# Step sizes of a selective scan: one half computed some slots sooner, a subtraction on GpSimd, the second half's sum in the next walk

### What is the reference?

```python
h = layernorm(x) * (1 + ca) + sa
x = x + ga * attn(h)                  # attn: the scan below, inner width 96, 16 states
h = layernorm(x) * (1 + cb) + sb
x = x + gb * ffn(h)                   # shared expert + top-1 of 8 routed experts

# inside attn, u = silu(conv3(in_proj(layernorm(h)))), per batch and position:
dbc   = u @ x_proj_W.T                # delta_r (6), B (16), C (16)
delta = softplus(delta_r @ dt_proj_W.T + dt_proj_b) * 0.001
state = exp(delta * A) * state + delta * B * u
y     = sum_n(state * C) + u * D_param
```

### What does the change do?

For chunks 1 to 3, Abs and Exp of half 0 run on ACT several slots sooner (slot 11 in place of 16; in the first walk 16 in place of 18), its Relu one slot after, and VectorE's 1 + e for it in slot 13 (18 in the first walk). Half 1 keeps its slots, or nearly. The subtraction of the correction goes from VectorE to POOL (`ease`), which makes it straight on the Relu's result, ahead of the sum with the logarithm. VectorE sums half 0 at the end of the walk and half 1 in slot 1 of the chunk's own walk, with its product in slot 2; before, only the first chunk did so. The Lns keep their slot but stand first in ACT's part for the next chunk.

```diff
-ABS, LOG_IN, LOG, STEP, STEP_U = ({0: a, 1: b, 2: b} for a, b in ((18, 16), (19, 17), (20, 18), (21, 19), (21, 20)))
+ABS = {0: (16, 18), 1: (11, 16), 2: (11, 16)}
+MAX = {0: (17, 18), 1: (12, 16), 2: (12, 16)}
+LOG_IN = {0: (18, 19), 1: (13, 17), 2: (13, 17)}
+EASE = {0: (19, 20), 1: (14, 18), 2: (14, 18)}
+LOG, STEP, STEP_U = ({0: a, 1: b, 2: b} for a, b in ((20, 18), (21, 19), (22, 20)))
@@ gpsimd
+            def ease(n, X):
+                gp.wait_ge(S["mx"], n * 2 + X + 1)
+                gp.wait_ge(S["wl"], n * 2 + X + 1)
+                nc.gpsimd.tensor_tensor(dl(n, X), dl(n, X), et[:, X, :], ALU.subtract).then_inc(S["ds"], 1)
...
             roots_x(2)
+            ease(0, 0)
...
+                if c == 0 and j == 0:
+                    ease(0, 1)
+                if n is not None:
+                    for X in range(2):
+                        if j == EASE[c][X]:
+                            ease(n, X)
@@ scalar
             def step_abs(n, X):
                 act.wait_ge(S["pv"], n * ITEMS + (I_D0, I_D1)[X] + 1)
+                if n >= 1:
+                    act.wait_ge(S["dlt"], (n - 1) * 2 + X + 1)
...
-            def step_size(n):
-                for X in range(2):
-                    step_abs(n, X)
-                for X in range(2):
-                    step_max(n, X)
-                for X in range(2):
-                    step_exp(n, X)
...
             def pro_slot(c, n, j):
+                if j == LOG[c]:
+                    logs(n)
...
-                if j == ABS[c]:
-                    step_size(n)
-                if j == LOG[c]:
-                    logs(n)
+                for X in range(2):
+                    if j == ABS[c][X]:
+                        step_abs(n, X)
+                        step_exp(n, X)
+                    if j == MAX[c][X]:
+                        step_max(n, X)
@@ vector
-            def log_in(n):
+            def log_in(n, X):
                 v.wait_ge(S["bs"], n + 1)
-                for X in range(2):
-                    v.wait_ge(S["ex"], n * 2 + X + 1)
-                    ch.link(V.tensor_scalar(cv[:, X, :], et[:, X, :], 1.0, None, ALU.add))
-                    V.scalar_tensor_tensor(et[:, X, :], cv[:, X, :], -1.0, et[:, X, :], ALU.add, ALU.subtract) \
-                        .then_inc(S["wl"], 1)
+                v.wait_ge(S["ex"], n * 2 + X + 1)
+                ch.link(V.tensor_scalar(cv[:, X, :], et[:, X, :], 1.0, None, ALU.add))
+                V.scalar_tensor_tensor(et[:, X, :], cv[:, X, :], -1.0, et[:, X, :], ALU.add, ALU.subtract) \
+                    .then_inc(S["wl"], 1)
 
             def step_sum(n, X):
-                v.wait_ge(S["mx"], n * 2 + X + 1)
+                v.wait_ge(S["ds"], n * 2 + X + 1)
                 v.wait_ge(S["sp"], n * 2 + X + 1)
-                ch.link(V.tensor_tensor(dl(n, X), dl(n, X), cv[:, X, :], ALU.add))
-                V.tensor_tensor(dl(n, X), dl(n, X), et[:, X, :], ALU.subtract).then_inc(S["dlt"], 1)
+                V.tensor_tensor(dl(n, X), dl(n, X), cv[:, X, :], ALU.add).then_inc(S["dlt"], 1)
...
             def pro_slot(c, n, j):
-                if j == LOG_IN[c]:
-                    log_in(n)
                 for X in range(2):
-                    if j == STEP[c]:
-                        step_sum(n, X)
-                    if j == STEP_U[c]:
-                        step_u(n, X)
-                if c == 0 and j == STEP_X1:
-                    step_sum(0, 1)
-                if c == 0 and j == STEP_X1 + 1:
-                    step_u(0, 1)
+                    if j == LOG_IN[c][X]:
+                        log_in(n, X)
+                if j == STEP[c]:
+                    step_sum(n, 0)
+                if j == STEP_U[c]:
+                    step_u(n, 0)
...
                 if scanned(c):
                     scan_tile(c, j)
+                    if j == STEP_X1:
+                        step_sum(c, 1)
+                    if j == STEP_X1 + 1:
+                        step_u(c, 1)
```

More of the change, by code:

```diff
@@ L1182, in _ @@
             ch.link(V.tensor_tensor(wrp[:, 1, :, :], wrT[:, :, :], wrp[:, 0, :, :], ALU.subtract))
-            log_in(0)
+            log_in(0, 0)
+            log_in(0, 1)
             v.wait_ge(S["mev"], 2)
```

### What does the profiler show before the change?

The page is one execution under the profiler, slowest core; times in us unless marked ns, Lnnn a source line. Parts: engine busy times, 40 slices in busy tenths (PEclk is TensorE's granted clock), DMA queues, the critical chain, the costliest instruction groups (busy, mean ns, idle before and its releaser), DMA issues.

```text
span 730.5 us, 11091 instructions
## 1 busy us (share of the span) xinstructions
PE 599.8 (82%) x3232; PEld 351.3 (48%) x3232; DVE 553.3 (76%) x1099; ACT 336.9 (46%) x706; POOL 430.9 (59%) x436
## 2 busy tenths in 40 slices
PE   3775668866867689995889889899789999999994
PEld 1532434433322244542445445566456666666662
DVE  5878998787877878889898987657936666666663
ACT  0348547676436565466544544364123333333330
POOL 1274786546996568985567765340057666666622
PEclk9998879998997899998899999999889999999998
DMA  7803223214656345453675558934033232222310
GB/s 218 218 0 101 76 59 99 79 57 127 186 178 205 101 144 153 151 190 117 209 251 161 161 179 286 429 156 144 30 101 102 84 84 85 71 87 89 87 34 9
DMA packets 58189, 96.75 MB, mean 132 GB/s; under 512 B 12009, under 2 KB 29684, under 8 KB 57013
## 3 DMA queue, kind: packets, MB, share of 16 engines
q1 hardware_dynamic: 49300, 80.27, 34.4%
q0 software_dynamic: 5616, 14.43, 6.8%
q10 hardware_dynamic: 3216, 1.35, 0.8%
HBM read 70.58 MB, written 26.35 MB: 133 GB/s over the span
## 4 chain that ended last, share of the span: by engine, by line
PE 52%; DVE 24%; issue 9%; POOL 6%; ACT 5%; DMA 2%; SPq 0%; DVEq 0%; POOLq 0%; ACTq 0%
PE PS L1669 9%; PE PS L1670 9%; PE PS L1671 9%; DVE WR L1219 5%; PE PS L1612 5%; DVE PS L1212 4%; PE PS L1676 3%; POOL WR L585 3%; PE PS L1555 2%; PE PS L1655 2%; PE PS L1603 2%; PE PS L1565 1%; PE PS L1513 1%; PE PS L1547 1%; PE PS L1662 1%
## 5 line engine op out<-in xcount | busy, mean ns | idle before, releaser
L585 POOL TENSOR_TENSOR WR<-WR 128x512 f32<-128x512 f32 x96 | 125.5, 1309 | 68.6 <-DVE WR L1219 65.6
L1219 DVE TENSOR_TENSOR_SCAN WR<-WR,PS 128x512 f32<-128x512 f32 x96 | 122.9, 1280 | 9.0 <-issue 4.6
L1612 PE MATMUL PS<-WR,CST 128*128 128x512 f32 x192 | 110.7, 660 | 3.3 <-POOL WR L585 3.3
L1603 PE MATMUL PS<-WR 96*128 96x512 bf16 x96 | 39.7, 415 | 63.0 <-DVE WR L1219 61.5
L834 ACT ACTIVATE WR<-H,WR 128x512 f32<-128x512 f32 x96 | 68.8, 717 | 34.0 <-DVE WR L1219 33.6
L1485 DVE TENSOR_TENSOR av<-sg,PS 128x512 f32<-128x512 f32 x39 | 26.8, 687 | 65.4 <-ACT sg L1000 65.4
L633 POOL DMA_INDIRECT H<-xs,idin x39 | 39.6, 1015 | 58.9 <-DVEq L1394 47.4
L650 POOL DMA_INDIRECT out<-yb,idout x39 | 39.3, 1009 | 52.2 <-DVE yb L1499 38.9
L1212 DVE TENSOR_TENSOR PS<-H,PS 128x512 f32<-128x512 f32 x96 | 65.7, 685 | 0.1
L1000 ACT ACTIVATE sg<-PS 128x512 f32<-128x512 f32 x39 | 23.3, 597 | 86.4 <-PE PS L1671 86.4
L1669 PE MATMUL PS<-WR,hT 128*128 x156 | 59.6, 382 | 0.0
(11 more groups left out here) (258 smaller groups left out, 1531.0 us busy)
## 6 DMA issues: line engine op xcount, KB each, us to landing
WR<-crows SPq DMA_DIRECT2D x64, 192.0 KB, 3.3
WR<-wsp SPq DMA_DIRECT2D x8, 1536.0 KB, 15.6
WR<-crows SPq DMA_DIRECT2D x64, 128.0 KB, 3.3
WR<-in_L_ffn_gate_up_proj SPq DMA_DIRECT2D x32, 256.0 KB, 3.3
wsp<-yb SPq DMA_DIRECT2D x24, 256.0 KB, 2.1
wsp<-WR SPq DMA_DIRECT2D x24, 256.0 KB, 2.1
WR<-crows SPq DMA_DIRECT2D x64, 64.0 KB, 3.6
WR<-in_L_ffn_down_proj SPq DMA_DIRECT2D x16, 256.0 KB, 3.0
```

Source lines behind the costliest of these rows:

```text
L585: nc.gpsimd.tensor_tensor(g[:, k % 2, :], hs[:, k % NH, :], cs[:, k % NCS, :], ALU.mult).then_inc(S["g"], 1)
L1219: V.tensor_tensor_scan(hs[:, k % NH, :], dA[:, k % 2, :], PS[:, i % 2, :], state[:, i:i + 1], ALU.mult, ALU.add).then_inc(S["sc"], 1)
L1603: T.matmul(PS[:, i % 2, :], sel[0:SR, i, :], parts(c, SR), start=True, stop=True) \
L1612: T.matmul(PS[:, 3, :], ident, g[:, (c * NTILE + i) % 2, :], start=(i in (0, NA)), stop=(i in (NA - 1, NTILE - 1))).then_inc(S["y"], 1)
```

### What were the times without the change?

| what | value |
|---|---|
| median of 3 runs | 733.49 us (732.55 to 734.06) |
| profiled execution | 732.33 us, span 730.5 us |
| PE matmul busy | 599.8 us (82%) |
| DVE busy | 553.3 us (76%) |
| POOL busy | 430.9 us (59%) |
| ACT busy | 336.9 us (46%) |
| chain that ended last | PE 52%, DVE 24%, issue 9%, POOL 6%, ACT 5%, DMA 2% |
| mean granted clock of PE | 0.939 |

### Faster or slower?

Faster: a run takes 1.5% less time than it did.

The changed kernel took 722.85 us (median of four runs, 720.82 to 727.44) where the kernel before took 733.75 us (732.55 to 734.06). The ratio is 0.9847, 95% interval 0.9811 to 0.9884: 1.5% faster.

The account below looks back on a forecast made before the run. VectorE was taken to set the pace at the ends of the first three walks. Of about 10 us relief, 4 us was counted, plus perhaps a few tenths from the Lns, giving 729.3 us, range 725.0 to 733.6 us.

Parts of the forecast that it names:

- only four tenths of the relief would reach the end: Ends of the first three walks: of about 10 us taken off VectorE, 4 us was counted, the rest lost in waits.
- VectorE's relief: At each of three walk boundaries, VectorE is relieved of some 3 to 3.7 us net, about 10 us in all.
- the Lns standing first: Lns put first in their slot near the walk ends: may give a few tenths of a microsecond more.
- work that is only moved: ScalarE's work for the next chunk's step sizes: only moved to other slots, with no cost booked.
- POOL's subtraction in slot 14, ahead of the expert's input, would delay TensorE: Slot 14: TensorE's first transposes come about 1.3 us later; with the relief all lost in TensorE waits, 735.5 us.

### Why the direction was right and the size was not

The scan of a chunk is a walk of 24 slots with one scan tile each. Near the end of each of the first three walks the next chunk's step sizes are made, in two halves of 128x512, half 0 and half 1: VectorE computes 1 + e, ACT (ScalarE) the two Lns of it, and VectorE the sums and products. A boundary is this place, up to the first slots of the next walk.

**The main cause is VectorE's shorter stretch of work at the boundary between two walks, and most of it came through.** The subtraction on POOL and half 1's sum and product in its own walk, with the rest of the change put back, took 726.24 us against 733.61 us, ratio 0.9887 (0.9852 to 0.9922). That is 8.3 us by the ratio (7.4 us between the medians), where the whole change has 11.2 us by its ratio 0.9847. The subtraction alone gave 0.9924, the later half 1 alone 0.9951. At the third boundary the interval from the scan of slot 19 to that of slot 21 fell from 13.39 to 7.78 us, and the operations that left it add up to 5.63 us. So the prediction had the mechanism right, and its direction was no luck.

**The step that failed first: only four tenths of the relief would reach the end.** The prediction had summed VectorE's relief to about 10 us and cut it to 4 us, because VectorE waits 3.06 us for TensorE's router product near the end of the second walk, and time won ahead of such a wait is lost in it. The pair of edits delivered about eight tenths of the 10 us. At the third boundary VectorE had no wait for TensorE between slots 19 and 21 in either kernel, so there was none for the gain to fall into. At the second boundary the loss did come about. These are two waits of the changed kernel there:

```profile
239.11 0.17 DVE L1269 COPY LG<-PS 128x8 f32<-128x8 f32 x1 [2.04 <-PE PS L1694]
...
252.64 0.17 DVE L1269 COPY LG<-PS 128x8 f32<-128x8 f32 x1 [4.03 <-PE PS L1694]
```

The first, 2.04 us, opened between the scans of slots 19 and 21. That interval still fell by 5.2 us, where 5.6 us of operations and 1.7 us of waiting for Ln had gone. The second is the very wait that the prediction had named, grown from 3.06 to 4.03 us, and the interval from slot 22 to slot 23 grew with it from 7.05 to 8.66 us, 1.6 us. So the discount's mechanism is real, but it acted at one boundary of three and took about 3.7 us in the trace, not 6 us of 10; a wait read at one boundary was taken to stand for all.

**The step that failed second: the Lns standing first were booked at a few tenths of a microsecond.** Moving them alone gave 0.9976 (1.8 us, interval 0.1 to 3.4 us). Taking them back from the kernel with the other two parts cost 4.0 us between the medians (722.27 to 726.24 us) and 2.8 us by the ratios (0.9849 and 0.9887). With the Lns behind, ACT waited 2.10 us for the convolution's matmuls, whose copy stood ahead of Ln, and then needed 1.28 us for the table; VectorE idled 2.88 us for the result. In the kernel before these idle times were 1.82 us at the first boundary and 2.42 us at the second:

```profile
160.77 0.69 DVE L1095 TENSOR_TENSOR H<-H,WR 128x512 f32<-128x512 f32 x1 [1.82 <-ACT WR L799]
...
241.20 0.69 DVE L1095 TENSOR_TENSOR H<-H,WR 128x512 f32<-128x512 f32 x1 [2.42 <-ACT WR L799]
```

In the changed kernel 0.72 us at the second was all that was left. The table load's 1.28 us agrees with the Trainium skill, "ScalarE: Activation LUTs", section "What ACT_TABLE_LOAD costs", which gives about 1283 ns. The drain of about 1380 ns that the same section adds to each switch is not in these rows: the load starts at 240.41 us, right behind the copy, and Ln at 241.70 us, right behind the load. Both rows with the wait for Ln were in the trace of before; the prediction read VectorE's durations beside them and passed over the idle times.

**The earlier half 0, booked as work that is only moved, is not free.** Alone it made the kernel 0.31% slower (736.4 us, interval 0.04% to 0.58%), while the other parts without it took 722.27 us, ratio 0.9849, against 0.9847 for the whole change. VectorE's pair of operations for 1 + e takes 2.0 us or more beside POOL's product and 1.1 us out of its way. Moved to a slot of its own, it met that product in the second and third walks (2.9 and 2.3 us) and missed it in the first (1.1 us). This is why the interval to slot 14 of the third walk grew by 2.0 us, from 4.21 to 6.22 us.

The prediction also feared that POOL's subtraction in slot 14, ahead of the expert's input, would delay TensorE. It did not in the third walk. With half 0 sooner and no subtraction on POOL, POOL was idle for 1.29 us there ahead of its product of slot 15, and the subtraction fell into that time:

```profile
315.69 1.27 POOL L595 TENSOR_TENSOR WR<-WR 128x512 f32<-128x512 f32 x1
...
316.93 1.09 POOL L563 TENSOR_TENSOR H<-H,WR 128x512 f32<-128x512 f32 x1
...
318.25 1.27 POOL L595 TENSOR_TENSOR WR<-WR 128x512 f32<-128x512 f32 x1 [0.24 <-DVE WR L1228]
```

From the scan of slot 14 to that of slot 17 it is 11.33 us before the change and after it.

**What the clock did.** A mean granted clock of 0.952 in the profiled execution, after 0.939, is part of the traces' difference. In the last walk, where nothing of the change acts but one sum and one product in slots 1 and 2, the interval to slot 20 fell from 6.41 to 4.72 us. Windows over it show why (length, then the busy time of PE, PEld, DVE, ACT and POOL with the instructions of each, then PEclk, the DMA share and GB/s), kernel before and then the changed one, each with one of its matmuls:

```profile
424.00:443.60 19.60, 18.50 (x97) 9.76 (x97) 16.21 (x24) 12.15 (x32) 13.74 (x14) 0.93 0.53 170
425.49 0.63 PE L1662 MATMUL PS<-WSh,hT 128*128 128x512 bf16 x1
```

```profile
414.50:432.40 17.90, 16.70 (x95) 9.38 (x96) 16.09 (x24) 12.17 (x31) 13.74 (x14) 1.00 0.60 184
415.00 0.38 PE L1675 MATMUL PS<-WSh,hT 128*128 128x512 bf16 x1
```

TensorE had half its clock (1.2 in place of 2.4 GHz) for a part of the first window: before, its 128x512 matmuls took 0.63 us there, and after, 0.38 us. The kernel with half 0 sooner alone, the slower one, has 4.73 us in the same place, so these 1.7 us are not a gain of the change.

In timed runs the clock moves the time too, so runs at like clocks are the better comparison. The changed kernel took 720.82 us at a mean of 0.952 and 727.44 us at 0.938, where the kernel before took 732.1 to 734.8 us at 0.937 to 0.939: 5 to 7 us less in that one run. With only half 0 put back, which has the ratio of the whole change, it took 721.1 to 722.4 us at 0.946 in three runs, and the kernel before 731.1 to 731.4 us at 0.945 in four: 9 to 10 us less. The pair of edits of the main cause took 724.9 to 727.7 us at 0.938 and 0.939, against the same 732.1 to 734.8 us. So most of the 11 us stays at a like clock. The small effects are less sure: at 0.944 to 0.946 half 1 later alone took 729.4 to 729.7 us, 1.4 to 2 us less than the kernel before at 0.945, and the Lns first alone 729.9 to 731.6 us, which can't be told from it. Whether the change itself raises the mean clock, no run here separates.

### What carries over to other kernels?

Where an engine's timeline shows operations back to back between two steps of the serial chain, start from their durations as won in full (here 5.61 of 5.63 us), and discount only at those places where the engine would then reach a wait; look at each place by itself, since a wait at one of three says little of the others. Read the idle times in that stretch as well: an operation that sits in order behind another that waits for a third engine (here Ln behind a convolution's copy) cost VectorE 1.82 and 2.42 us of waiting. And price a moved VectorE operation by what POOL does in its new slot, not by its short duration.

### What did the runs show of the hardware?

In these traces VectorE operations that read two 128x512 f32 tiles from SBUF take 0.69 us out of POOL's way and often 1.46 to 1.65 us when a POOL product is under way, and POOL's product stretches from 1.27 to 1.63 or 1.72 us in its turn. The 1 + e, with one such operand, took 0.41 us alone and 1.40 us beside POOL. It looks like waiting, not sharing. In the changed kernel's slot 13, VectorE's operation starts at 310.59 us and ends at 312.22 us, 0.55 us after POOL's has ended at 311.67 us, not much short of the 0.69 us that it needs alone. The Trainium skill, "SBUF — State Buffer", section "SBUF: two separate sides", says so: VectorE, with two SBUF inputs, and GpSimd take a shared pair of ports in turn, each for a whole instruction. The trace agrees as far as these rows go. VectorE's scan, which has one operand in PSUM, stayed at 1.28 us in all 96 places in both kernels.
